# A scan's sums to the output of a two-layer network: four stages as one, in blocks of 512 tokens

### What does this kernel compute?

```python
x = L0_attn_x
x = _layernorm(x + L0_attn(x))
x = _layernorm(x + L0_ffn(x))          # mixture of 8 experts
x = _layernorm(x + L1_attn(x))         # Mamba-2 scan, 64 heads, 4096 channels
x = _layernorm(x + L1_ffn(x))
# end of L1_attn: norm over the 4096 channels, then the output product
gn = (gr * lax.rsqrt(mean(gr * gr) + 1e-05)) * norm_w
return gn @ W_out.T
# L1_ffn, weights int8 (512x2048, 512x2048, 2048x512), scales float32
gate = jax.nn.silu(qmatmul(x, w_gate, s_gate))
up = qmatmul(x, w_up, s_up)
return qmatmul(gate * up, w_down, s_down)
```

### What does the change do?

`scan_end`, `turn`, `keep`, `ffn_weights`, `ffn` and `norm_out` become one stage, `finish`, with one set of engine programs. The int8 gate and up weights are loaded into `w8` (16 KB of each partition) by two transfers issued in the scan at step STEPS - QT, and cast at the start of `finish` (3 slots on ACT, 5 on DVE); `w_down` goes into four slots of `w8` as they come free and is cast by ACT in FFN steps 0 to 3. Block 0 is summed, normed, turned and split ahead of the FFN. For each later block this is put into steps 0 to 10 of the FFN of the block before, and scaling, adding, norm and store of a block's output into steps 0 to 10 of the next block. The parts stay in SBUF, in two buffers. The gate and up sums have one PSUM bank each in place of two; two banks serve as the ring for sums and transposes. The loops over steps are unrolled.

```diff
@@
 AK = 3 + 3 * GH
-def scan(nc, g, D, tables, hist, ssq_dram, acc_dram):
+def scan(nc, g, D, tables, hist, ssq_dram, acc_dram, w8, Wgate, Wup):
@@
         w_in, wo_in, e_in = ([sem(f"{n}{b}") for b in range(k)] for n, k in (("w_in", NW), ("wo_in", NWO), ("e_in", NE)))
         sums_in, bc_in, acc_out, ssq_out = ([sem(f"{n}{c}") for c in range(QT)] for n in ("sums_in", "bc_in", "acc_out", "ssq_out"))
         small_in = [sem(f"small_in{b}") for b in range(2)]
-        tab_in, cleared, setup = sem("tab_in"), sem("cleared"), sem("setup")
+        tab_in, cleared, setup, w8_in = sem("tab_in"), sem("cleared"), sem("setup"), sem("w8_in")
         ip, ip_read, conv_step, conv, hist_kept, silu = sem("ip"), sem("ip_read"), sem("conv_step"), sem("conv"), sem("hist_kept"), sem("silu")
         arg, relued, exped, decay, xt, xdt_made, xdd_made, ce_made = (sem(n) for n in ("arg", "relued", "exped", "decay", "xt", "xdt_made",
                                                                                "xdd_made", "ce_made"))
@@
                         if n + NW < NB * PER:
                             sp.wait_ge(ip, n + 1)
                             load_w(n + NW)
+                    if t == STEPS - QT:
+                        for n, W in enumerate((Wgate, Wup)):
+                            sp.dma_start(w8[:, n * EK:(n + 1) * EK, :], W.rearrange("(k p) n -> p k n", p=P)).then_inc(w8_in, 16)
                     if 0 <= t < STEPS and c == QT - 1 and b % GROUPS == GROUPS - 2 and b + 2 < NB:
                         sp.wait_ge(ip, (b + 2) * PER)
@@
...
+                sp.wait_ge(w8_in, 32)
...
@@
                 add_out(STEPS - 1)
-def scan_end(nc, g, X, x_dram, acc_dram, ssq_dram, mv):
+FF = 2048
+FT = FF // P
+def finish(nc, g, x_dram, acc_dram, ssq_dram, w8, Wdown, scales, s_down, out):
+    PER, NT = 4, NCH * FT
+    RING = 2
+    SUMS_AT, TURN_AT = 0, (9, 9, 10, 10)
+    SLOTS = 2 * EK
     with ExitStack() as ctx:
         sb = lambda name, shape, dt=F32: ctx.enter_context(nc.sbuf_tensor(name, shape, dt))
...
+        pb = lambda name: ctx.enter_context(nc.psum_tensor(name, [P, CHUNK], F32))
+        X, acc, ssq = sb("fi_X", [P, TT, E]), sb("fi_acc", [P, PER, E]), sb("fi_ssq", [P, 2, CHUNK])
+        wg, wu, wd = sb("fi_gate", [P, EK, FF], F32R), sb("fi_up", [P, EK, FF], F32R), sb("fi_down", [P, FT, E], F32R)
+        xh, xl = ([sb(f"fi_x{p}{b}", [P, EK, CHUNK], F32R) for b in range(2)] for p in ("h", "l"))
+        sc, sdn, ones = sb("fi_sc", [P, 2, FT]), sb("fi_sdn", [P, E]), sb("fi_ones", [P, 1])
+        fz = sb("fi_fz", [P, 2, CHUNK])
+        fh, fl = sb("fi_fh", [P, 2, CHUNK], F32R), sb("fi_fl", [P, 2, CHUNK], F32R)
+        rs, ln, on = sb("fi_rs", [P, TT]), sb("fi_ln", [P, TT]), sb("fi_on", [P, TT])
+        mv, omv = sb("fi_mv", [P, TT, 2]), sb("fi_omv", [P, TT, 2])
+        st, ost = sb("fi_st", [P, 2, 6]), sb("fi_ost", [P, 2, 6])
+        pg, pu, pd = pb("fi_pg"), pb("fi_pu"), [pb(f"fi_pd{k}") for k in range(PER)]
+        ring = [pb(f"fi_ring{b}") for b in range(RING)]
+        sem = lambda name: g.sem("fi_" + name)
+        a_in, x_in, o_out = ([sem(f"{n}{k}") for k in range(PER)] for n in ("a_in", "x_in", "o_out"))
+        ss_in, w_in = [sem(f"ss_in{c}") for c in range(NCH)], [sem(f"w_in{k}") for k in range(EK)]
+        vec_in, made, by_act, by_dve = sem("vec_in"), sem("made"), sem("w_by_act"), sem("w_by_dve")
+        sums, rms_ready, rms_root, rms_inv = sem("sums"), sem("rms_ready"), sem("rms_root"), sem("rms_inv")
+        added, stats, aggr, ln_ready, ln_root, ln_inv = (sem(n) for n in ("added", "stats", "aggr", "ln_ready", "ln_root", "ln_inv"))
+        normed, turned, x_high, x_low = sem("normed"), sem("turned"), sem("x_high"), sem("x_low")
+        gate, up, silu, fused, high, low, down = (sem(n) for n in ("gate", "up", "silu", "fused", "high", "low", "down"))
+        scaled, o_added, o_stats, o_aggr, o_ready, o_root, o_inv, o_normed = (
+            sem(n) for n in ("scaled", "o_added", "o_stats", "o_aggr", "o_ready", "o_root", "o_inv", "o_normed"))
+        byte = lambda slot: w8[:, slot, :].bitcast(mybir.dt.int8)
+        res = w8[:, EK:, :].bitcast(F32)
+        gu = [w[:, k, :] for w in (wg, wu) for k in range(EK)]
+        BY_ACT = (0, 3, 6)
+        BY_DVE = tuple(n for n in range(SLOTS) if n not in BY_ACT)
+        place_sums = lambda c: (PER + 1) * c
+        place_turn = lambda i: (PER + 1) * (i // PER) + 1 + i % PER
+        cols = lambda i: slice(i % PER * P, (i % PER + 1) * P)
+        four = lambda c: slice(PER * c, PER * (c + 1))
         with nc.Block() as block:
             @block.gpsimd
@@
             @block.sync
             def _(sp):
...
+                def load_tile(i):
+                    k = i % PER
+                    sp.dma_start(acc[:, k, :], acc_dram[:, i, :]).then_inc(a_in[k], 16)
+                    sp.dma_start(X[:, i, :], x_dram[i * P:(i + 1) * P, :]).then_inc(x_in[k], 16)
+                def load_sums(c):
+                    sp.dma_start(ssq[:, c % 2, :], ssq_dram[:, c * CHUNK:(c + 1) * CHUNK]).then_inc(ss_in[c], 16)
+                def load_ready(c):
+                    for i in range(PER * c, PER * (c + 1)):
+                        sp.wait_ge(added, i - PER + 1)
+                        load_tile(i)
+                def put_out(c):
+                    for k in range(PER):
+                        i = PER * c + k
+                        sp.wait_ge(o_normed, i + 1)
+                        sp.dma_start(out[i * P:(i + 1) * P, :], res[:, k, :]).then_inc(o_out[k], 16)
+                load_sums(0)
+                for i in range(PER):
+                    load_tile(i)
+                for k in range(EK):
+                    if k in BY_ACT:
+                        sp.wait_ge(by_act, BY_ACT.index(k) + 1)
+                    else:
+                        sp.wait_ge(by_dve, BY_DVE.index(k) + 1)
+                    sp.dma_start(w8[:, k, :].rearrange("p (k n) -> p k n", k=4),
+                                 Wdown[4 * k * P:4 * (k + 1) * P, :].rearrange("(k p) n -> p k n", p=P)).then_inc(w_in[k], 16)
+                sp.dma_start(sc[:, :, :], scales).then_inc(vec_in, 16)
+                sp.dma_start(sdn[:, :], s_down.partition_broadcast(P)).then_inc(vec_in, 16)
+                load_sums(1)
+                load_ready(1)
+                sp.wait_ge(sums, 1)
+                load_sums(2)
+                load_ready(2)
+                sp.wait_ge(sums, 2)
+                load_sums(3)
+                put_out(0)
+                load_ready(3)
+                for c in range(1, NCH):
+                    put_out(c)
+                for k in range(PER):
+                    sp.wait_ge(o_out[k], 16 * NCH)
             @block.tensor
             def _(pe):
+                def await_ring(n):
+                    if n < RING:
+                        return
+                    c, m = divmod(n - RING, PER + 1)
+                    if m == 0:
+                        pe.wait_ge(rms_ready, c + 1)
+                    else:
+                        pe.wait_ge(x_low, PER * c + m)
+                def sum_squares(c):
+                    n = place_sums(c)
+                    await_ring(n)
+                    pe.wait_ge(ss_in[c], 16)
+                    for k in range(PER):
+                        mm = pe.matmul(ring[n % RING][:, k:k + 1], ssq[:, c % 2, k * P:(k + 1) * P], ones[:, :], start=True, stop=True)
+                    mm.then_inc(sums, 1)
+                def turn_tile(i):
+                    n = place_turn(i)
+                    await_ring(n)
+                    pe.wait_ge(normed, i + 1)
+                    for k in range(EK):
+                        mm = pe.transpose(ring[n % RING][:, k * P:(k + 1) * P], X[:, i, k * P:(k + 1) * P], g.ident[:, :])
+                    mm.then_inc(turned, 1)
+                def gate_up(t):
+                    c, f = divmod(t, FT)
+                    for w, ps, done in ((wg, pg, gate), (wu, pu, up)):
+                        if t:
+                            pe.wait_ge(silu if done is gate else fused, t)
+                        for k in range(EK):
+                            pe.matmul(ps[:, :], w[:, k, f * P:(f + 1) * P], xl[c % 2][:, k, :], start=(k == 0), stop=False)
+                            mm = pe.matmul(ps[:, :], w[:, k, f * P:(f + 1) * P], xh[c % 2][:, k, :], start=False, stop=(k == EK - 1))
+                        mm.then_inc(done, 1)
+                def times_down(t):
+                    c, f = divmod(t, FT)
+                    pe.wait_ge(low, t + 1)
+                    if c == 0 and f % 4 == 0:
+                        pe.wait_ge(by_act, len(BY_ACT) + f // 4 + 1)
+                    for k in range(PER):
+                        if f == 0 and c:
+                            pe.wait_ge(scaled, PER * (c - 1) + k + 1)
+                        at = slice(k * P, (k + 1) * P)
+                        pe.matmul(pd[k][:, :], fl[:, t % 2, at], wd[:, f, :], start=(f == 0), stop=False)
```

(230 more changed lines are left out.)

162 lines of the change are left out of this document (removed).

### What did one profiled run look like?

One profiled execution on the slowest core, in us unless ns is written; L12 is line 12 of the kernel. 1 busy time (PEld: TensorE's weight loads), 2 busy tenths in 40 slices (PEclk: granted clock), 3 DMA queues, 4 the chain that ended last, 5 costly groups with the idle time before them and its releaser, 6 DMA issues. The chain is left out here.

```text
span 3881.8 us, 58521 instructions
## 1 busy us (share of the span) xinstructions
PE 3480.2 (90%) x21032; PEld 2447.4 (63%) x21032; DVE 2671.2 (69%) x5043; ACT 1887.6 (49%) x2413; POOL 911.5 (23%) x823
## 2 busy tenths in 40 slices
PE   8569999999999689766999999999999999719997
PEld 6434444444444477654777777777777777617775
DVE  3177777777775444444899889988998899653333
ACT  3126666666676421212666666666666666322222
POOL 0102222222222000001344434443444344300000
PEclk9769999999999869967999999999999999859998
DMA  6313434344441210026455655565556555450001
GB/s 222 66 33 103 95 101 95 101 91 107 83 114 53 77 57 1 26 113 214 160 176 175 212 179 176 176 212 180 176 176 211 179 176 176 166 198 22 22 0 43
DMA packets 248277, 479.76 MB, mean 124 GB/s; under 512 B 42880, under 2 KB 56448, under 8 KB 243776
## 3 DMA queue, kind: packets, MB, share of 16 engines
q1 hardware_dynamic: 245360, 455.19, 38.7%
q10 hardware_dynamic: 2640, 20.97, 1.3%
HBM read 371.96 MB, written 103.55 MB: 122 GB/s over the span
## 5 line engine op out<-in xcount | busy, mean ns | idle before, releaser
L461 ACT ACTIVATE probs<-prob_scores 128x1024 f32<-128x1024 f32 (+3 forms) x640 | 572.9, 897 | 438.1 <-PE prob_scores L389 429.8
L409 PE MATMUL times_v<-probs,VS 128*64 128x256 f32 (+2 forms) x4608 | 612.8, 382 | 14.1 <-ACT outT L488 13.0
L508 DVE TENSOR_REDUCE part_max<-ring 128x1 f32<-128x512 f32 x768 | 494.0, 686 | 124.7 <-PE ring L381 122.9
L59 PE MATMUL sc_pip<-sc_xh,sc_wl 128*128 128x512 f32 x1024 | 453.2, 443 | 24.7 <-DMA sc_xl<-x_low 21.0
L409 PEld LDWEIGHTS times_v<-probs,VS 128*64 128x64 f32 x4608 | 279.9, 136 | 254.1 <-issue 163.0
L61 PE MATMUL sc_pip<-sc_xh,sc_wh 128*128 128x512 f32 x1024 | 405.8, 396 | 0.0
L60 PE MATMUL sc_pip<-sc_xl,sc_wh 128*128 128x512 f32 x1024 | 402.2, 393 | 0.0
L1383 POOL TENSOR_TENSOR sc_xdd<-sc_xdt,sc_small 128x512 f32<-128x512 f32 x128 | 248.3, 1940 | 640.6 <-DVE sc_xdt L1605 640.6
L381 PE MATMUL ring<-KS,QS 48*128 48x512 f32 (+3 forms) x1280 | 265.2, 410 | 75.3 <-DVE part_max L508 27.4
L1596 DVE SCALAR_TENSOR_TENSOR sc_ca<-sc_xr,sc_chan,sc_ca 128x512 f32<-128x512 f32 x384 | 292.3, 761 | 13.6
L389 PE MATMUL prob_scores<-QS,KS 50*128 50x512 f32 (+3 forms) x1280 | 298.9, 464 | 1.6 <-ACT probs L461 1.6
(11 more groups left out here) (328 smaller groups left out, 7122.3 us busy)
## 6 DMA issues: line engine op xcount, KB each, us to landing
sc_wh<-scan_W_high SPq DMA_DIRECT2D x256, 256.0 KB, 2.7
sc_wl<-scan_W_low SPq DMA_DIRECT2D x256, 256.0 KB, 3.0
sc_ce<-scan_expa SPq DMA_DIRECT2D x128, 512.0 KB, 5.2
sc_woh<-scan_Wo_high SPq DMA_DIRECT2D x128, 256.0 KB, 3.9
sc_wol<-scan_Wo_low SPq DMA_DIRECT2D x128, 256.0 KB, 4.7
w_raw<-in_Wg SPq DMA_DIRECT2D x64, 256.0 KB
scan_W_high<-w_hi SPq DMA_DIRECT2D x64, 256.0 KB, 2.0
scan_W_low<-w_lo SPq DMA_DIRECT2D x64, 256.0 KB, 2.3
```

Source lines behind the costliest of these rows:

```text
L59: pe.matmul(out, ll, rh, start=start, stop=False)
L409: mm = pe.matmul(po[MV * s:MV * (s + 1), CHUNK - w + n * h:CHUNK - w + (n + 1) * h], VS[p % 2][:, j, :], PT[u % NPT][:, s, n * h:(n + 1) * ...
L461: act.activation(PT[u % NPT][:, :, 0:w], pb[u % 2][:, :, 0:w], ACT.Exp).then_inc(exped, 1)
L508: dve.tensor_reduce(to, slot(n)[:, 0:w], AX.X, ALU.max).then_inc(emptied, 1)
```

### How fast was the old version?

| What | Value |
|---|---|
| time, median of 3 runs | 3883.79 us (3882.13 to 3885.96) |
| profiled execution, its time | 3884.12 us |
| profiled execution, its span | 3881.8 us |
| busy: PE / DVE / ACT | 90% / 69% / 49% of the span |
| 3370 to 3405 us: PE busy, granted clock, DMA | 9.99 of 35 us, 0.60, 231 GB/s |
| 3405 to 3440 us: PE busy, DVE busy | 11.20 and 33.59 of 35 us |
| 3440 to 3480 us: PE busy, DMA | 0.00 of 40 us, 305 GB/s |
| 3600 to 3640 us: PE busy, DVE busy, ACT busy, granted clock | 40.00, 10.11 and 9.96 of 40 us, 1.00 |
| 3860 to 3882 us: PE busy, DVE busy | 0.00 and 13.71 of 22 us |
| one 128x512 pass on DVE: residual add, `bn_stats`, product with the scale | 0.72, 0.69, 0.68 us |
| the same: norm (`tensor_scalar`), low part | 0.54, 0.69 us |
| one 128x512 pass on ACT: silu, high part of the fused product | 0.69, 0.63 us |
| ACT cast of a weight slot; one ACT table load | 1.91, 1.28 us |
| 32 small products of `scan_end` (16 sums of squares) | 6.96 us |
| last norm on DVE ends; span ends | 3875.28 us; 3881.8 us |

### Did it help?

Run time went down by 2.6%.

The changed kernel takes 3782.68 us (median of 4 runs, 3778.03 to 3785.41); the kernel before takes 3882.96 us (4 runs, 3881.36 to 3885.96) on the same chip. The ratio is 0.974, with a 95% interval of 0.9723 to 0.9756: 100 us less. The profiled executions span 3881.8 and 3783.7 us, 98.1 us apart, and this is how that splits. The stretches run from one row of the timelines to the next.

The account below looks back on a forecast made before the run. The prediction held the kernel bound after the scan by what delays the first FFN product, then the products, then the last norm. 3883.8 - 85 - 2 - 7 + 1 gave about 3791 us, between 3781 and 3806.

Parts of the forecast that it names:

- the largest term: Between the first transfer behind the scan and the first FFN product: 107.2 us before, 22 us left, a gain of 85.
- 22 us for what is left: Ahead of the first FFN product: casts 8 us, four tiles 6.5, roots and inverses 1.5, norms 2, turning and splitting 4.
- The claim that weights, store and return drop out of the path: Ahead of the FFN: weights' loading, the store of the parts and their return leave the path entirely; within the 85 us.
- The FFN: First to last FFN product: 370.6 us before, about 368 after, a gain of 2.
- the one on slack: FFN steps: DVE has about 2.8 us free, adding an output and an input tile wants 3.3; a few slip, 4 us.
- The turns and sums on PE: Inside the FFN: PE also makes three blocks' turns (four times 0.63 us) and sums (up to 1.7 us), 12 us.
- Start and end of the FFN: At the FFN's two ends: another 4 us beside its steps and side work.
- The tail: Behind the last FFN product: 26 us before, 19 after with four tiles left, a gain of 7.
- the last store: At the tail's end, behind the last norm: takes 6.5 us as before.
- The scan's loss: In the scan's last four steps: the 2 MB loaded there may delay its own transfers, a guessed 1 us lost.
- The way to the other side: FFN steps: single gate and up banks make PE wait, 7.1 us a step, 106 us lost, about 3897; slower: chance 0.02.

### Why was the prediction right, and where its terms missed?

The forecast was 3791 us, from four terms: 85 us ahead of the first FFN product, 2 in the FFN, 7 behind it, 1 lost in the scan. The measured time is 3782.7. The direction and the largest term were right; two gains were forecast 4 to 6 us too small each and one cost was guessed too low. The measured time lies near the low end of the stated range, 3781 to 3806 us.

**The main cause.** From the first transfer behind the scan to the first FFN product the kernel took 107.2 us before and 21.0 after: 86.3 of 98.1 us. What left the way to this product is the norm of three blocks, the store of 8 MB of intermediate tiles with the return of the first block, and the weights' loads. The forecast had 22 us for what is left and 85 for the gain, from the same items: casts, four tiles of adds, norms, turns. Undone one at a time, the parts have these prices. The norm of all 16 tiles put ahead of the FFN again cost 29.1 us (50.1 in place of 21.0, time 3810.0). A store of 8 MB and the return of 2 MB put back ahead of the FFN cost 29.6 us (50.5, time 3814.7), with the store at 419 GB/s and no engine at work. The early load of seven of the eight slots of gate and up weights alone, in the kernel before, gave 7.7 us there (99.5 in place of 107.2) and left the time at 3880.2 us, ratio 0.998 to 1.0. That is 66 us shown by runs, of 86, if the parts add up, for no run undid two at once. The rest was not run apart. Norm, turn and split of a tile took 1.05 us in the kernel before. Of these the norm, 0.48 us, is in the 29.1 already, so the 12 tiles that left give about 7 us, an estimate from its rows. About 13 us are left. In them lie the barriers between stages and the loading and casting of the `w_down` weights, which also left this stretch; how they share it stays open.

**The claim that weights, store and return drop out of the path** was right for this stretch, but they are not equals. The store and the return (29.6 us) are worth four times as much as the early load of the weights (7.7 us), and that load came back in part as a cost in the scan.

**The FFN** was forecast at 368 us and took 362.4 (370.6 before), a gain of 8 and not 2. The step that failed is the one on slack: DVE was said to have 2.8 us free in a step and to need 3.3, so that some steps would slip, at 4 us in all. The 2.8 was read too low: in the kernel before DVE was busy for 10.1 of 40 us, which leaves 4.1 us in a step of 5.44, 3.3 of them in one piece. None slipped. A step without turns or sums takes 5.52 us in every block, with DVE busy for 44 of 90 us or for 33 of 87, and also with the norms or the output's norm taken out. There is slack beyond that too. In the step that starts at 3508.07 us silu came late behind a table load of ACT, DVE's pass behind it started 0.5 us late, at 3512.49, and PE's next products followed without a wait. The turns and sums on PE were put at 12 us and took 8.2: the sums' 1.7 us a block came from products that ran at a granted clock of 0.50 (3383 to 3390 us before), and at the high level they take 0.9; the turns take 1.8 us a block and not 2.5. Start and end of the FFN, put at 4 us, come to 1.0. Against these gains stood a cost nobody forecast: the step itself grew from 5.44 to 5.52 us, 5.1 us over 64. Alternating two PSUM banks in the last block left it at 5.52, and its cause is open.

**The tail** was forecast at 19 us and took 14.4 (25.75 before). The term mis-sized is the last store: it was taken as before, 6.5 us from the last norm to the end, and is 3.2 us (3780.5 to 3783.7). Before, 4 MB went out in the 12.9 us from the first store's issue to the end, about 325 GB/s, and a store of 512 KB took 4.5 us to land (median); so the 6.5 us were in good part a queue, not the latency of one store. Now 1 MB is left and its four stores land in 2.4 us (median). With all 16 tiles normed and stored at the end the last norm lay 5.9 us ahead of the end again, and the tail was 22.6 us, so 8.2 of the 11.3 gained are the work of the 12 tiles that moved. The term's remaining 1.3 us lie ahead of the norms, where scaling, adding and root took 9.3 us and not 10.6.

**The scan's loss** was guessed at 1 us and is 4.3: its last stretch, from the issue of its last load of output weights to that of its last store, takes 29.8 us with the 2 MB in it, 25.5 before, and 25.5 again with the load moved out of the scan. The load that was issued behind them came so late that DVE waited 2.6 us and PE 3.8, where PE had waited 2.5 before. (By the Trainium skill, page "DMA: Bandwidth & Descriptors", section "Queues, rings and completion order", a DMA engine takes the descriptors of one queue's ring in order, and all of SP's transfers go into one ring on each engine; the trace agrees, since the load behind the 2 MB was in use no sooner than 10.6 us after its issue, against a median of 5.2 us to land.) The product that came after the wait ran at the low clock level: four 128x128 products of that step took 0.64 us together, 0.39 in the steps before. The late load is 1.8 us of the loss and these slow products are 2.5: a kernel with the same scan, changed only in the PSUM banks of the last block, had the same wait but the high level behind it, and its last stretch took 27.7 us, 2.2 more than before the change.

**The way to the other side**, PE waiting for silu in every step because gate and up have one bank each, was priced at 7.1 us a step and did not occur: in the FFN's rows PE waits for DVE 1.5 us ahead of the first step and 0.4 in the last, and for ACT never.

### What carries over to other kernels?

Price a stage boundary by the time from the last product before it to the first one behind it, and split that time by what each transfer and pass in it is for: here a store and return of intermediate tiles cost as much as the norm of three quarters of the data. Work that filled another engine's idle time beside this TensorE-bound loop was free, as nothing in it had to be ready within the same step; only its products counted. A prefetch moved into a busy stage can be paid for by the load that is issued right behind it. To issue it behind the last load that the stage still needs would be the next thing to try; no run here did.

### What did the runs show of the hardware?

The length of the first FFN step depended on TensorE's granted clock: its first products took 0.63 us each at the low level, after 31 us without a product, and the step 7.05 us; in the changed kernel, where turns had run just before, they took 0.40 us from the second on and the step 4.56. With the norms ahead turns ran just before as well, and the products still took 0.63 us, and two kernels whose code is the changed kernel's up to there (the output's norm and store moved to the end, two PSUM banks in the last block) took 0.63 us too, with a first step of 6.43 and 6.27 us. So the same code can start at either level; a microsecond or two at such a place isn't a property of a change.

A steady row of products was 2% slower in one stage than in another with the same shapes and a full granted clock: 24 products in 5.52 and in 5.44 us. This was the same to 0.01 us in the plain steps of every block and in six kernels. Alternating PSUM banks did not change it, and its cause is open.
